# in_proj of blocks 1 to 5 as three fp32r products of split operands, with moved graph products, loads and flag

## What was changed

`in_proj` of blocks 1 to 5 takes its weights and its rows as a high and a low fp32r part and sums three products of parts in place of one float32 product. ScalarE writes the high part of the rows where it wrote the rows, and the high part of the weights once; VectorE computes the low parts, the rows' after each `turn`. The parts of the weights lie where expert 0's weights were loaded early, so expert 0 is loaded after the `in_proj` of block 5. In each block four graph products that stood between the transposes and the next `in_proj` go ahead of the transposes. The flag is a comparison on each partition, summed by a product with ones and read out by ScalarE, in place of a transpose and two VectorE instructions. `a_own * th0` goes behind the scan of the late rows, `w_out` of the first tile waits for a later step, and `keep_clock` (products whose result isn't used) goes from 14 to 23 and from 6 to 9. Two small loads move to the end of the adjacency's queue, and GpSimd's `pool_second` goes ahead of `root_of_rows`.

```diff
--- before.py
+++ after.py
@@ -175,6 +175,10 @@
         wdt_high = shared_parts[:, 1536:1536 + DI]
         b2_sb = view(7184, D)[0:NE]
         preT = view(7184, CD, BL)
+        preT_high = shared_parts[:, 7184:7184 + CD * BL].rearrange("p (c l) -> p c l", c=CD)
+        preT_low = shared_parts[:, 3088:3088 + CD * BL].rearrange("p (c l) -> p c l", c=CD)
+        win_high = arena_parts[0][:, 2048:2048 + CD * DI].rearrange("p (c n) -> p c n", c=CD)
+        win_low = arena_parts[0][:, 3072:3072 + CD * DI].rearrange("p (c n) -> p c n", c=CD)
         b0_rows = (view(7696, BL), view(3600, BL))
         pre = view(8208, TB, D)
         xdbl = view(8720, BL)
...
@@ -471,6 +477,8 @@
             for b in LOADS:
                 sync.dma_start(arena[b][:, 0:HEAD, :], adj_t[b, :, 0:HEAD]).then_inc(adj_head[b], 16)
                 sync.dma_start(arena[b][:, HEAD:NT, :], adj_t[b, :, HEAD:NT]).then_inc(adj_tail[b], 16)
+            for to, of in ((vec[:, :], vectors), (gb[:, :], gnn_b.partition_broadcast(P))):
+                sync.dma_start(to, of).then_inc(early_loaded, 16)
             for to, of in ((win[:, :, :], w_in), (wx[:, :, :], w_x),
                            (wdt, w_dt),
                            (wout[:, :, :], w_out)):
@@ -478,9 +486,12 @@
             for b in range(NB):
 
                 sync.wait_ge(gnn_done, TILES_BEFORE[b + 2])
-                sync.dma_start(w1_of(b).rearrange("p (a n) -> p a n", a=CD), w1[b])\
-                    .then_inc(experts_loaded[b], 16)
-                sync.dma_start(w2_of(b), w2[b]).then_inc(experts_loaded[b], 16)
+                if b == OWN:
+                    sync.wait_ge(inproj_done, CI * (OWN - 1))
+                for e in {0: (), OWN: (OWN, 0)}.get(b, (b,)):
+                    sync.dma_start(w1_of(e).rearrange("p (a n) -> p a n", a=CD), w1[e])\
+                        .then_inc(experts_loaded[e], 16)
+                    sync.dma_start(w2_of(e), w2[e]).then_inc(experts_loaded[e], 16)
 
                 sync.wait_ge(xdbl_kept, b + 1)
                 sync.dma_start(bc_rows[:, b * BL:(b + 1) * BL], xdbl[DTR:XD, :]).then_inc(bc_saved, 16)
@@ -538,6 +549,9 @@
 
                 me.wait()
                 me.did(pool.tensor_tensor(poolsum[:, 0, :], poolsum[:, 0, :], poolsum[:, 1, :], ALU.add))
+
+            def pool_last(i):
+
                 me.wait()
                 pool.wait_ge(heads_summed, i + 1)
                 if i >= 2:
@@ -565,13 +579,16 @@
             pool_first(0)
             root_of_x(1, XP - 1, XP)
             pool_second(0)
+            pool_last(0)
             for i in range(NB):
                 if i + 1 < NB:
                     pool_first(i + 1)
                 add_diagonal(i)
+                if i + 1 < NB:
+                    pool_second(i + 1)
                 root_of_rows(i)
                 if i + 1 < NB:
-                    pool_second(i + 1)
+                    pool_last(i + 1)
 
             def root_of_unit(k):
                 n = 2 * len(UNITS[k])
@@ -818,16 +835,25 @@
 
             def in_proj(b):
                 src = preT_own if b == OWN else preT
+                split = 0 < b < OWN - 1
+                if split:
+                    pe.wait_ge(win_lowered, 1)
+                    pe.wait_ge(preT_lowered, CD * b)
                 pe.wait_ge(preT_kept, CD * (b + 2))
                 for m in range(CI):
                     if b == OWN:
                         pe.wait_ge(gnn_read, NT)
                     elif b:
                         pe.wait_ge(u_made, CI * (b - 1) + m // 2 * 2 + 2)
+                    to = ps[:, conv_bank(b) + m // 2, (m % 2) * BL:(m % 2 + 1) * BL]
+                    r = slice(m * P, (m + 1) * P)
                     for c in range(CD):
-                        ins = pe.matmul(ps[:, conv_bank(b) + m // 2, (m % 2) * BL:(m % 2 + 1) * BL],
-                                        win[:, c, m * P:(m + 1) * P], src[:, c, :],
-                                        start=(c == 0), stop=(c == CD - 1), skip_group_check=True)
+                        if split:
+                            ins = matmul_split(pe, to, (win_high[:, c, r], win_low[:, c, r]),
+                                               (preT_high[:, c, :], preT_low[:, c, :]), c == 0, c == CD - 1)
+                        else:
+                            ins = pe.matmul(to, win[:, c, r], src[:, c, :],
+                                            start=(c == 0), stop=(c == CD - 1), skip_group_check=True)
                     ins.then_inc(inproj_done, 1)
 
             def gate_proj():
@@ -883,6 +909,7 @@
             def first_b(b):
 
                 pe.wait_ge(xdbl_kept, b + 1)
+                pe.wait_ge(preT_lowered, CD * min(b + 1, OWN - 2))
                 pe.wait_ge(preT_kept, CD * min(len(UNITS), b + 3))
                 if b == OWN:
                     pe.wait_ge(bu0_made, OWN)
@@ -901,7 +928,7 @@
             at = 27
             for b in range(OWN - 1):
                 due = NT * TB * b
-                cuts = [at + 3, max(at + 20, due), max(at + 22, due), max(at + 25, due)]
+                cuts = [at + 3, max(at + 24, due), max(at + 24, due), max(at + 25, due)]
                 if b == OWN - 2:
 
                     cuts = [at + 3, len(later), len(later), len(later)]
@@ -948,18 +975,18 @@
 
             pe.wait_ge(worst_made, 1)
             pe.wait_ge(u_made, CI * NB)
-            pe.matmul(ps[0:1, 1, 0:P], worst[:, :], ident[:, :], start=True, stop=True,
+            pe.matmul(ps[0:1, 1, 0:2], worst[:, :], ones[:, 0:2], start=True, stop=True,
                       skip_group_check=True).then_inc(worst_turned, 1)
 
 
             pe.wait_ge(gate_made, CI)
             pe.wait_ge(gc_made, 1)
-            keep_clock(14)
+            keep_clock(23)
             for t in range(TB):
                 pe.wait_ge(yg_made, t + 1)
                 ins = w_out(a_own, t, False, True)
             ins.then_inc(mamba_done, 1)
-            keep_clock(6)
+            keep_clock(9)
             for t in range(TB):
                 pe.wait_ge(xm_made, t + 1)
                 for a in range(CD):
@@ -1032,8 +1059,6 @@
         def _(act):
             me = Steps(act, act_step)
             act.dma_start(w_gnn, gnn_wt).then_inc(w_gnn_loaded, 16)
-            for to, of in ((vec[:, :], vectors), (gb[:, :], gnn_b.partition_broadcast(P))):
-                act.dma_start(to, of).then_inc(early_loaded, 16)
 
             def keep_zT(i):
                 act.wait_ge(z_turned, i + 1)
@@ -1104,7 +1129,7 @@
                 elif k == OWN + 1:
                     to = preT_own[:, :, 0:P]
                 else:
-                    to = preT
+                    to = preT_high if 1 < k < OWN else preT
                     if k > 1:
                         act.wait_ge(inproj_done, CI * (k - 1))
                 for c in range(CD):
@@ -1156,6 +1181,8 @@
 
             act.wait_ge(weights_loaded, 16 * WEIGHTS)
             act.activation(wdt_high, wdt, ACT.Copy).then_inc(wdt_rounded, 1)
+            act.wait_ge(gnn_done, TILES_BEFORE[2])
+            act.activation(win_high, win[:, :, 0:DI], ACT.Copy).then_inc(win_rounded, 1)
             def take_inproj(b):
                 if b:
                     act.wait_ge(halo_moved, b)
@@ -1232,6 +1259,8 @@
             for m in range(CI):
                 act.activation(th0[:, m, :], rsum[:, m, :], ACT.Tanh, scale=ahalf_neg(ahalf, m, 0),
                                bias=tanh_bias[:, :]).then_inc(th0_made, 1)
+            act.wait_ge(worst_turned, 1)
+            act.activation(flag[:, :], ps[0:1, 1, 0:1], ACT.Copy).then_inc(flag_made, 1)
             act.wait_ge(al_made, 2)
             act.activation(al_flat, al_flat, ACT.Exp).then_inc(al_exp, 1)
             act.wait_ge(tl_made, 2)
@@ -1466,6 +1495,16 @@
             dve.scalar_tensor_tensor(wdt_parts[:, :], wdt_high, vcol(V_SPLIT), wdt, ALU.mult, ALU.add)\
                 .then_inc(wdt_split, 1)
 
+            dve.wait_ge(win_rounded, 1)
+            dve.tensor_tensor(win_low, win[:, :, 0:DI], win_high, ALU.subtract).then_inc(win_lowered, 1)
+
+            def lower_preT(k):
+
+                dve.wait_ge(preT_kept, CD * (k + 1))
+                for c in range(CD):
+                    dve.scalar_tensor_tensor(preT_low[:, c, :], ps[:, T_, c * BL:(c + 1) * BL], vcol(V_W1 + c),
+                                             preT_high[:, c, :], ALU.mult, ALU.subtract).then_inc(preT_lowered, 1)
+
             def split_dt(b):
 
                 dve.wait_ge(xdbl_kept, b + 1)
@@ -1484,6 +1523,7 @@
                 if b >= 2:
                     first_state(b - 2)
                 if b < OWN - 2:
+                    lower_preT(b + 2)
                     split_dt(b)
             graph_rows(OWN + 1)
             split_dt(OWN - 2)
@@ -1535,14 +1575,10 @@
             me.did(dve.tensor_reduce(worst[:, :], decays[:, :, :].rearrange("p m n -> p (m n)"),
                                      AX, ALU.max))
             me.wait()
```

(30 more changed lines are left out.)

## What the kernel has to compute

```python
x = x + gnn(layernorm(x), adj)          # relu(D^-1/2 (adj+I) D^-1/2 @ x @ W.T + b)
xr = rmsnorm(layernorm(x)) @ W_in       # 256 -> 2*512: in_proj (xs) and gate (res)
xs = silu(causal_conv4(xr[:, :512]))
x_dbl = xs @ W_x                        # dt, B, C
delta = softplus(x_dbl[:, :32] @ W_dt + b_dt)
dA_cs = exp(flip(cumsum(flip(shift(delta * A)))))
x = cumsum(delta * xs * B * dA_cs) / (dA_cs + 1e-12)
y = (x . C + xs * Dp) * silu(res)       # then y @ W_out, and the experts
```

## Where the time went without the edit

| what | value |
|---|---|
| median of 3 runs | 328.56 us (327.0 to 329.14) |
| the profiled execution, own time | 329.58 us |
| span in the profile, slowest core | 328.0 us (cores 322.7 to 328.0) |
| PE busy | 284.1 us (87%) |
| DVE busy | 213.5 us (65%) |
| ACT busy | 178.4 us (54%) |
| POOL busy | 122.7 us (37%) |
| chain that ended last, by engine | PE 51%, DVE 14%, issue 13%, POOL 8%, ACT 7%, DMA 4% |
| line 828 (`in_proj`) from shared `preT`, PE busy | 25.3 us, 112 records |
| PE idle ahead of line 805 (`turn`), 60 to 212 us | 4.6 us in 5 waits, longest 1.8 us |
| PE busy in 105 to 135, 135 to 165, 165 to 195 us | 27.46, 29.30, 28.60 us |
| granted TensorE clock in 225 to 242, 242 to 262, 262 to 300 us | 0.70, 0.84, 0.86 |

### Its profile

One profiled execution on the slowest core, in us unless ns is written; L12 is line 12 of the kernel. 1 busy time (PEld: TensorE's weight loads), 2 busy tenths in 40 slices (PEclk: granted clock), 3 DMA queues, 4 the chain that ended last, 5 costly groups with the idle time before them and its releaser, 6 DMA issues.

```text
span 328.0 us, 5317 instructions; the slowest of 8 cores (322.7 to 328.0 us)
## 1 busy us (share of the span) xinstructions
PE 284.1 (87%) x1460; PEld 244.2 (74%) x1460; DVE 213.5 (65%) x477; ACT 178.4 (54%) x333; POOL 122.7 (37%) x161
## 2 busy tenths in 40 slices
PE   0489999989999799999999999884779388999994
PEld 0368888878988687878878788673557267999994
DVE  0469999852428256394967758887677853587652
ACT  0325521212026266595958768799886734977450
POOL 1427788772010101240606142245188018842000
PEclk9999999999999999999999999979659776999999
DMA  6899999940300030302103030400400000000001
GB/s 155 225 372 327 340 350 339 342 178 12 118 0 3 0 132 1 134 1 92 41 10 124 1 132 1 134 0 1 138 1 2 0 0 3 1 2 0 2 0 37
DMA packets 6912, 30.75 MB, mean 94 GB/s; under 512 B 856, under 2 KB 1632, under 8 KB 4704
## 3 DMA queue, kind: packets, MB, share of 16 engines
q1 hardware_dynamic: 6448, 29.90, 27.3%
q10 hardware_dynamic: 432, 0.49, 0.9%
HBM read 29.86 MB, written 0.52 MB: 93 GB/s over the span
## 4 chain that ended last, share of the span: by engine, by line
PE 51%; DVE 14%; issue 13%; POOL 8%; ACT 7%; DMA 4%; DVEq 1%; POOLq 0%; SPq 0%; ACTq 0%
PE ps L64 15%; PE ps L731 15%; PE ps L828 5%; PE ps L848 5%; PE ps L711 4%; DMA xrow<-x 4%; DVE ps L1427 4%; ACT ps L1170 2%; DVE arena L1413 2%; ACT shared L1166 1%; PE ps L805 1%; PE ps L940 1%; POOL shared L545 1%; PE ps L724 1%; POOL shared L540 1%
## 5 line engine op out<-in xcount | busy, mean ns | idle before, releaser
L731 PE MATMUL ps<-zw,arena 128*128 128x256 f32 x512 | 116.9, 381 | 0.0
L731 PEld LDWEIGHTS ps<-zw,arena 128*128 128x128 f32 x512 | 95.7, 190 | 13.8 <-issue 1.7
L1427 DVE SCALAR_TENSOR_TENSOR ps<-shared,vec,ps 128x256 f32<-128x256 f32 x96 | 38.4, 484 | 19.0 <-ACT ps L1170 19.0
L1359 DVE TENSOR_REDUCE shared<-arena 128x256 f32<-128x2048 f32 x8 | 29.7, 3714 | 3.6 <-DMA arena<-adj_t 3.5
L589 POOL TENSOR_TENSOR arena<-arena,shared 128x1024 f32<-128x1024 f32 x6 | 14.1, 2357 | 46.8 <-ACT ps L1170 46.8
L64 PE MATMUL ps<-shared_parts,arena_parts 128*128 128x256 f32 x192 | 27.1, 303 | 0.7 <-DVE shared_parts L1621 0.7
L64 PEld LDWEIGHTS ps<-shared_parts,arena_parts 128*128 128x128 f32 x192 | 26.2, 211 | 0.8 <-issue 0.8
L828 PE MATMUL ps<-shared,win 128*128 128x256 f32 x112 | 25.3, 379 | 0.0
L64 PE MATMUL ps<-arena_parts,shared_parts 128*128 128x256 f32 x192 | 24.3, 283 | 0.0
L64 PEld LDWEIGHTS ps<-arena_parts,shared_parts 128*128 128x128 f32 x192 | 23.5, 192 | 0.3 <-issue 0.3
L828 PEld LDWEIGHTS ps<-shared,win 128*128 128x128 f32 x112 | 21.3, 190 | 2.9
(11 more groups left out here) (195 smaller groups left out, 502.4 us busy)
## 6 DMA issues: line engine op xcount, KB each, us to landing
arena<-adj_t SPq DMA_DIRECT2D x16, 1024.0 KB, 31.0
arena<-w SPq DMA_DIRECT2D x16, 512.0 KB, 4.2
xrow<-x SPq DMA_DIRECT2D x4, 512.0 KB, 11.2
win<-w_in SPq DMA_DIRECT2D x1, 1024.0 KB, 30.9
wout<-w_out SPq DMA_DIRECT2D x1, 512.0 KB, 28.5
shared<-gnn_wt ACTq DMA_DIRECT2D x1, 256.0 KB, 8.0
wx<-w_x SPq DMA_DIRECT2D x1, 256.0 KB, 29.2
shared<-w_dt SPq DMA_DIRECT2D x1, 256.0 KB, 27.2
```

Of the source, the lines that this page charges most:

```text
L731: ins = pe.matmul(ps[:, GNN_BANK[k], i * D:(i + 1) * D], arena[t // TB][:, j, (t % TB) * P:(t % TB + 1) * P], zw[:, j, :], start=start, st ...
L1359: dve.tensor_reduce(colsum[:, i % 2, 0, :], arena[b][:, HEAD:NT, :].rearrange("p j l -> p l j"), AX, ALU.add).then_inc(cols_summed, 1)
L1427: ins = dve.scalar_tensor_tensor(u, stage[:, i, j:j + BL], vcol(V_CW + TAPS * i + j), u, ALU.mult, ALU.add)
```

## On the chip

New time over old: 0.966, so faster.

The change took the median from 328.85 us (327.0 to 329.32) to 317.45 us (316.78 to 318.13): a ratio of 0.966, with a 95% interval of 0.962 to 0.971. The span of the slowest core in the profile is 315.5 us against 328.0 us.

The account below looks back on a forecast made before the run. It took nearly full TensorE, and a chain through `turn`, graph products and `in_proj` closing just behind, to bound the loop. Loop 5, flag 1 and clock 2 us, less 0.5, made 7.5 us: 321 us, range 316 to 326.5 (8 in 10).

Parts of the forecast that it names:

- a step that was set to nothing: Load stage: the earlier adjacency and pooling only return the weights' rounding cost, at most 0.5 us, so no gain was counted.
- the 0.5 us held back for collisions: Whole sum: half a microsecond taken off the gains of 5, 1 and 2 us for collisions.
- Loop, forecast 5 us in five blocks: Loop, 96 to 204 us: period falls from 18.59 to about 17.6 us, 1 us in each of five blocks.
- The split was to save 0.6 us of TensorE a block: Loop, `in_proj`: 24 products of parts at 118 ns take 2.8 us against 3.45 us; 3 us over five blocks.
- 3.9 us had been counted from the norms: Loop: low part waits behind four scans (2.67 us), takes 0.9 us; `in_proj` starts 3.9 us after the norms, before 4.5 us.
- The rounding of the weights: Rounding the `in_proj` weights into parts costs at most 0.5 us, once.
- the earlier adjacency and pooling: Load stage: they return as much as rounding the weights costs, at most 0.5 us.
- Tail: After the loop: 1 us without the VectorE reduction and its waits, plus 2 us at the last `w_out`.
- The flag: Tail: without the VectorE reduction at 251.76 us and its waits, 1 us saved.
- the granted clock at the last `w_out`: Tail: more filling products keep the clock high; 8 records take 1.7 us instead of 3.76 us, 2 us less.
- The rival: VectorE's two extra PSUM reads set the period, `in_proj` waits behind scans; with its second half 330 us; no separate chance given.
- its second half: Tail part of the rival: both `w_out` tiles run in a row at the low clock, 2 x 3.76 us.

## Afterwards

### Why the prediction was right in its direction and range, and where its steps missed

Forecast was a gain of 7.5 us, to 321 us; measured were 11.1 us by the stages of the traces and 11.4 us by the medians, to 317.45 us. The largest error is a step that was set to nothing. The errors had both signs: the loop gave 1.7 us less than forecast, and the stretch ahead of it, the load stage and the experts gave 0.9, 2.9 and 1.0 us that the sum didn't have; the 0.5 us held back for collisions wasn't lost. That the result still lay in the range is in part the luck of that offset.

**The main cause of the measured outcome** is that TensorE waits less, and in the tail runs at the higher clock, not that its products got cheaper. The load stage (start to the first transpose of normed rows) became 2.9 us shorter, the loop and the stretch ahead of it 4.1 us, and what comes behind it 4.0 us. The largest single part is the move of four graph products ahead of the transposes: with `in_proj` in float32 throughout, it alone took the loop and the stretch ahead of it from 118.1 to 112.9 us, 5.2 us. The products of split parts, which most of the diff is about, brought nothing on top: with `in_proj` in float32 and all else as in the change the kernel took 317.2 us. With one part put back at a time, the small loads cost about 1.0% of the kernel's time, GpSimd's old order 0.9% (of which the load stage shows 0.4%, 1.2 us), the old places of the graph products 0.8%, the shorter filling 0.6% (not clear of noise by the times alone). The whole change gave 3.4%; that these four come to about as much is no proof, since they overlap and the flag and the order of `a_own * th0` were not put back.

**Loop, forecast 5 us in five blocks, measured 3.3 us in five periods and 0.9 us in the stretch ahead.** A period is the time from one block's `x_proj` to the next block's. That the graph products ahead of the transposes shorten the way to `in_proj` was right; with them put back behind, the two stages grew by 2.3 us. Two sizes were off. The split was to save 0.6 us of TensorE a block, from a product of parts at 118 ns. In the loop 24 products took 2.96 us, 123 ns each, so the work shrank by 0.5 us. In blocks 1 and 2, where no scan stands in the way, the period was 17.5 us, 0.2 us below the float32 kernel's 17.7 us; in blocks 3 to 5 it was 18.2 us, 0.5 us above it. The low part was rightly placed behind the four scans, but the way round them was reckoned too short, with a period of 17.6 us in place of 18.2 us: from the start of the scans to `in_proj` it measured 4.39 us (2.68 scans, 0.18 copy, 0.89 low part, the rest handing over), where 3.9 us had been counted from the norms, and TensorE stood 0.95 us before `in_proj`. With the low part ahead of the scans the period was 17.5 us, and the kernel took 315.7 us. The prediction did not ask what each part brings without the other: with the graph products in their old places the split did shorten the two stages, by 1.8 us, and with them moved it lengthened them by 1.1 us. The rounding of the weights, reckoned at up to half a microsecond, doesn't show. The Trainium skill, "FP8 and Floating Point Precision", section "TensorE Precision Notes", counts four passes for a true float32 product; 431 ns in float32 against 123 ns for a product of parts, 3.5 to 1, roughly agrees.

**Load stage, forecast nothing, measured 2.9 us.** The prediction said that the earlier adjacency and pooling return what the rounding costs, half a microsecond. This is the step that failed. The chain of the kernel before showed it: from 50 to 72 us it is one GpSimd instruction after another, 6.02 us for each piece, with no wait for a load. Two things held the stage: the late start, 18.2 us for GpSimd's first piece, and that pace. After the change the first piece starts at 16.1 us, a piece takes 5.77 us, and the chain hangs on the adjacency's transfer until 64.1 us, not on GpSimd. With the small loads on the second queue the first transpose came 2.3 us later than with them behind the adjacency, with GpSimd's old order 1.2 us later. The two overlap, since together they give 2.9 us.

**Tail (from the end of the loop to the last `w_out`), forecast 3 us, measured 3.0 us, and 1.0 us more in the experts.** The flag was worth 1.1 us on VectorE (forecast 1 us) and the order of `a_own * th0` 0.6 us, both on the slowest core. The remaining 1.3 us go, by subtraction, to the granted clock at the last `w_out`: on the slowest core 1.00 in place of 0.50 (2.4 GHz in place of 1.2 GHz), forecast at 2 us. With the filling products put back from 23 and 9 to 14 and 6, `w_out` ran slower on all eight cores, and the stretch took 2.0 us more over the six cores without a clock of 0.81, so the parts don't simply add up. The sum of the tail came out as forecast, its terms did not. A higher clock where the experts begin was not in the sum: over the first 18 us of the experts the mean granted clock of the cores was 0.86 before the change and 0.95 after it. With the shorter filling the same six cores took 0.7 us more for the experts; this part rests on one execution of each kernel.

**The rival** (VectorE sets the period, `in_proj` waits behind the scans) was true as a mechanism in three of five blocks, but it took back only 0.5 us a block against float32; its second half, the low clock for both `w_out` tiles, came only in the kernel with the filling put back, and there 16 records took 5.3 to 6.6 us, not 7.5 us.

### What to carry to other kernels

Here the cheaper product paid only when the engine that makes its operands was done before it was wanted: look where the new instruction stands in the program order of that engine, and put it ahead of work that nothing waits for. When a chain of waits is one engine's instructions without a gap, as GpSimd's while a load runs, that engine and not the load sets the pace; a swap of two of its steps brought 1.2 us here, where the new algorithm for `in_proj` brought none. Two savings on one chain of waits are worth less together than alone, so price the second with the first in place. Small loads that are needed late should be queued behind the large ones that are needed first.

### What the runs showed of the hardware

- 226 KB of small loads on a second queue at the start delayed the first adjacency half piece by 2.2 us (18.3 against 16.1 us, mean of the cores), three times what their bytes take at 340 GB/s, while the first piece of x came at the same 7.6 us.
- The granted clock was not only at its two levels of 0.50 and 1.00. With the filling put back, cores 4 and 5 had 0.81 in every window from 270 to 308 us and did 77 or 78 products in 10 us (280 to 300 us), where cores 6 and 7 at 1.00 did 85 or 86: a tenth fewer products at a clock a fifth lower. In the kernel after the change cores 2 and 3 had 0.81 from 280 to 290 us, cores 0 and 1 1.00. The Trainium skill, "TensorE: Matmul & The Clock Gate", Part 1, "Seeing it yourself", has a peak-current limiter that takes the whole die to 13/16 (0.81). The value agrees; that two cores of a die had it and two stood at full clock doesn't, and here the measurement decides.
- Behind a shorter filling and 2.6 to 4.5 us of idle time the 16 records of `w_out` took 5.3 to 6.6 us; behind the longer filling and 0.6 us of idle time they took 3.7 us on all eight cores.
